# Last block of an eight-layer network: tokens handled in four parts of 16 tiles instead of two halves of 32

## The diff under test

Both expert layers of the block with two results per token (F, H) take four parts of 16 token tiles; the one with one result per token (B) keeps two halves. A part takes 2 x 16 + 8 = 40 expert tiles, so F and H have 160 tiles each. The plan is given new times: part 0 of F is routed and dispatched in the edge layer, parts 1 to 3 follow 68 us apart from the end of the edge layer; a part's side work (combine, convolution, norm, logits, routing) begins 22 us after its share of the experts' time (the last 10 us before), stretched by 1.38 except in the last; H's dispatches have ranks 2.56 us apart, the time of two sends, so that the sends of one part come in one run. A dispatch in the plan now waits for the part before. The TensorE bank used for the count of the routing and for G's aggregation gets explicit waits for its readers and is a resource of the plan. PARTS of Combine is renamed RING.

```diff
-HALVES = ((0, 32), (32, 32))
+PARTS = {1: ((0, 32), (32, 32)), 2: ((0, 16), (16, 16), (32, 16), (48, 16))}
-def half_tiles(h, top_k=2):
-    return top_k * HALVES[h][1] + SPARE
+def part_tiles(h, top_k=2):
+    return top_k * PARTS[top_k][h][1] + SPARE
...
+class SharedBank:
+    def __init__(self, bank):
+        self.bank, self.read = bank, None
+    def before_write(self, pe):
+        if self.read is not None:
+            pe.wait_ge(*self.read)
+    def read_at(self, sem, count):
+        self.read = (sem, count)
...
-        plan.add((name, step, None), "DVE", 0.7 if step == chosen + 7 else 0.55, before, rank=rank + 0.6 * step)
+        plan.add((name, step, None), "DVE", 0.6 if step == chosen + 7 else 0.4, before, rank=rank + 0.4 * step,
+                 gives="shared" if step == Route.COUNT_READ else None)
...
-    t0, n = HALVES[h]
+    t0, n = PARTS[top_k][h]
     for t in range(t0, t0 + n):
-        before = [last_step(f"r{m}{h}", route.STEPS), *after] if t == t0 else [(name, 0, t - 1)]
+        before = [last_step(f"r{m}{h}", route.STEPS), (f"d{m}{h - 1}", 0, t0 - 1), *after] if t == t0 else [(name, 0, t - 1)]
         plan.add((name, 0, t), "POOL", 1.28 * top_k, before, rank=rank + every * (t - t0))
...
+SLOW, SPREAD, BACK, NEXT, WAIT, RATE, LATE, SEND = 1.38, 2.56, -3.0, 68.0, 5.0, 2.33, 22.0, 2.56
...
-    every, slower = 6.9, 8.5
-    half_done = every * groups_of(0)[-1] + 24
-    edges_due = lambda g: every * g if g <= groups_of(0)[-1] + 1 else every * (groups_of(0)[-1] + 1) + slower * (g - groups_of(0)[-1] - 1)
+    n, w = part_tiles(0), 2.56
+    edges_due = lambda g: 7.0 * g
     plan_edges(plan, edges_due)
...
+    for h in range(parts):
+        start = edges_due(groups_of(0)[-1]) + 18 if h == 0 else edges_due(NG - 1) + BACK + NEXT * (h - 1)
+        plan_norm(plan, f"nF{h}", h, start, ("eE", 17, groups_of(h)[-1]))
+        plan_logits(plan, "F", h, lambda g: start + 2 + 2.0 * (g - first_group(h)),
+                    lambda g: [(f"nF{h}", PieceNorm.STEPS - 1, None)] + ([last_step(f"rF{h - 1}", Route.STEPS)] if h else []))
+        plan_route(plan, "F", h, start + 8)
+        plan_dispatch(plan, "F", h, start + 20, SEND)
...
-    first = sent + 3
-    middle = first + 1.28 * (2 * half[1] + half_tiles(0))
-    gated.run(half_tiles(0), first, middle)
-    plan_dispatch(plan, "F", 1, first, (middle - 6 - first) / half[1], [("dF0", 0, half[0] - 1)])
...
-    gated.run(6, middle, middle + land)
-    gated.run(beside, middle + land, middle + land + chain)
-    routed = middle + land + chain
-    left = half_tiles(1) - 6 - beside
-    end = routed + 1.28 * (2 * half[0] + left)
-    gated.run(left, routed, end)
-    plan_gated(plan, gated)
-    side(0, middle + land)
-    plan_dispatch(plan, "H", 0, routed, (end - 3 - routed) / half[0])
+    first = edges_due(NG - 1) + WAIT
+    per_tile = RATE
+    end = first + per_tile * all_tiles()
+    gated.run(all_tiles(), first, end)
+    plan_gated(plan, gated)
+    for h in range(parts):
+        g0, last = first_group(h), h == parts - 1
+        start, slow = first + per_tile * n * (h + 1) + (-10 if last else LATE), 1.0 if last else SLOW
+        plan_combine(plan, "F", h, lambda g: start + slow * 2.5 * (g - g0))
+        plan_norm(plan, f"nG{h}", h, start + slow * 10, (f"cF{h}", 4, groups_of(h)[-1]))
+        plan_convolution(plan, h, lambda g: start + slow * (14 + 4.2 * (g - g0)))
+        plan_norm(plan, f"nH{h}", h, start + slow * 30, (f"gG{h}", 12, groups_of(h)[-1]))
...
+        plan_route(plan, "H", h, start + slow * 44)
+        plan_dispatch(plan, "H", h, start + slow * 56, 2.56 if last else SPREAD)
     start = end + 6
-    routed = start + 8 + chain
-    end = routed + 2.56 * half[1]
-    gelu.run(half_tiles(0) // 2, start, routed)
-    side(1, start + 8)
-    plan_dispatch(plan, "H", 1, routed, (end - 2 - routed) / half[1])
-    gelu.run(half_tiles(1) // 2, end, end + w * half_tiles(1) // 2)
+    last = start + w * (all_tiles() // 2 + PARTS[2][-1][1])
+    gelu.run(all_tiles() // 2, start, last)
     plan_gelu(plan, gelu)
-    plan_combine(plan, "H", 0, lambda g: routed + 10 + 8.0 * g)
-    plan_combine(plan, "H", 1, lambda g: end + w * half_tiles(1) / 2 + 12 + 2.0 * (g - first_group(1)))
+    for h in range(parts):
+        plan_combine(plan, "H", h, lambda g: start + (last - start) * (h + 1) / parts + 10 + 2.5 * (g - first_group(h)))
     return plan.solve()
```

More of the change, by code:

```diff
@@ L955 @@
 REST = (slice(1, 16), slice(16, P))
-HALVES = ((0, 32), (32, 32))
-def half_tiles(h, top_k=2):
-    return top_k * HALVES[h][1] + SPARE
+PARTS = {1: ((0, 32), (32, 32)), 2: ((0, 16), (16, 16), (32, 16), (48, 16))}
+def part_tiles(h, top_k=2):
+    return top_k * PARTS[top_k][h][1] + SPARE
 def first_tile(h, top_k=2):
-    return sum(half_tiles(i, top_k) for i in range(h))
+    return sum(part_tiles(i, top_k) for i in range(h))
 def all_tiles(top_k=2):
-    return first_tile(len(HALVES), top_k)
+    return first_tile(len(PARTS[top_k]), top_k)
 EXPERTS = {
@@ L1529, in __init__ @@
     def __init__(self, sc, g_in, top_k=2):
-        n = max(n for _, n in HALVES)
-        nt = max(half_tiles(h, top_k) for h in range(len(HALVES)))
+        n = max(n for _, n in PARTS[top_k])
+        nt = max(part_tiles(h, top_k) for h in range(len(PARTS[top_k])))
         self.g_in, self.nt = g_in, nt
@@ L1594, in count @@
             pe.wait_ge(self.chosen_ready, h + 1)
[L1595 to L1598, removed]
+            self.bank.before_write(pe)
+            flat, bank = b.any_chosen[:, 0:n, :].rearrange("p t e -> p (t e)"), self.bank.bank
+            self.nc.tensor.matmul(bank[:, 0:n * E], b.tri[:, :], flat, start=True, stop=True)
+            self.nc.tensor.matmul(bank[:, n * E:2 * n * E], b.ones[:, :], flat, start=True, stop=True).then_inc(self.counted, 1)
+            self.bank.read_at(self.routed, (m.top_k + 1) * h + 1)
         return {self.CHOSEN: count}
@@ L1834, in landed @@
     def landed(self, eng, h):
-        done = sum(n for _, n in HALVES[0:h + 1])
+        done = sum(n for _, n in PARTS[self.K][0:h + 1])
         for u in range(SENDS):
@@ L1865, in of @@
         if self.word_of.get(phase) != j:
-            h = max(h for h in range(len(HALVES)) if first_tile(h, self.K) <= tile)
+            h = max(h for h in range(len(PARTS[self.K])) if first_tile(h, self.K) <= tile)
             self.eng.wait_ge(self.routed, (self.K + 1) * (h + 1))
@@ L1912, in load @@
             self.room_free(sp)
-        for h in range(len(HALVES)):
+        for h in range(len(PARTS[self.m.top_k])):
             if 2 * pair == first_tile(h, self.m.top_k):
@@ L2731, in follow, with first_group, groups_of @@
                 run(item)
[L2734 to L2739, removed]
+def first_group(h, top_k=2):
+    return PARTS[top_k][h][0] // GT
+def groups_of(h, top_k=2):
+    return range(first_group(h, top_k), first_group(h, top_k) + PARTS[top_k][h][1] // GT)
 def last_step(name, steps):
@@ L2814, in plan_gated @@
         early = lambda p, pairs, odd=1: ("xF", p, 2 * (pair - pairs) + odd)
-        half = int(t >= first_tile(1))
+        part = max(h for h in range(len(PARTS[2])) if first_tile(h) <= t)
         if t % 2 == 0:
-            landed = [("dF%d" % h, 1, None) for h in range(len(HALVES)) if t == first_tile(h)]
+            landed = [("dF%d" % h, 1, None) for h in range(len(PARTS[2])) if t == first_tile(h)]
             landed += [("eE", 15, NG - 1)] if t == 0 else []
@@ L2821, in plan_gated @@
         load, tails = ("xF", 0, 2 * pair), ("xF", 12, 2 * pair)
-        plan.add(k(13), "SP", 0.6, [k(5, GatedRun.W_SLOTS), last_step("rF%d" % half, Route.STEPS), ("eE", 15, NG - 1)], seen=3.8, rank=r[13])
+        plan.add(k(13), "SP", 0.6, [k(5, GatedRun.W_SLOTS), last_step("rF%d" % part, Route.STEPS), ("eE", 15, NG - 1)], seen=3.8, rank=r[13])
         plan.add(k(1), "PE", 0.12, [load, k(2, 1)], rank=r[1])
@@ L2845, in plan_gelu @@
         folded = [last_step("fold", FoldedAffine.STEPS)] if p == 0 else []
-        half = max(h for h in range(len(HALVES)) if first_tile(h) <= 2 * p)
-        landed = [("dH%d" % h, 1, None) for h in range(len(HALVES)) if 2 * p == first_tile(h)]
+        part = max(h for h in range(len(PARTS[2])) if first_tile(h) <= 2 * p)
+        landed = [("dH%d" % h, 1, None) for h in range(len(PARTS[2])) if 2 * p == first_tile(h)]
         plan.add(k(0), "SP", 0.45, [k(1, slots), k(10, slots)] + first + landed, seen=2.4, rank=r[0])
-        plan.add(k(11), "SP", 1.2, [k(3, GeluRun.W_SLOTS), last_step(f"rH{half}", Route.STEPS)] + folded, seen=4.0, rank=r[11])
+        plan.add(k(11), "SP", 1.2, [k(3, GeluRun.W_SLOTS), last_step(f"rH{part}", Route.STEPS)] + folded, seen=4.0, rank=r[11])
         plan.add(k(1), "PE", 0.23, [k(0), k(2, 1)] + ([("xF", 10, last)] if p == 0 else []), rank=r[1])
@@ L2903, in plan_convolution @@
         plan.add(k(5), "DVE", 0.72, [k(4), back(10, 2)], rank=r + 4.0, gives="sums")
-        plan.add(k(7), "PE", 0.9, [k(5), k(14), back(9, 1)], rank=r + 5.0)
```

(57 more changed lines are left out.)

135 lines of the change are left out of this document (59 added, 76 removed).

## The program it belongs to

```
x = x + _L2_gnn_ref(_layernorm(x), adj, ...)             # E
x = x + _L2_ffn_ref(_layernorm(x), router_w, w1, w2, w3) # F: 8 experts, top 2, silu(x w1) * (x w3), w2
x = x + _L3_gnn_ref(_layernorm(x), adj, nodemask, W, b)  # G: relu(A_norm (x W + b)) per graph
x = x + _L3_ffn_ref(_layernorm(x), gamma, ..., W2, b2)   # H: norm again, 8 experts, top 2, gelu, W2

# F (H alike): every token goes to its two best experts, weighted
logits = flat @ router_w.T
topk_probs, topk_idx = jax.lax.top_k(softmax(logits), 2)
h = silu(einsum('nc,ehc->neh', flat, w1)) * einsum('nc,ehc->neh', flat, w3)
out = einsum('ne,nec->nc', gates, einsum('neh,ech->nec', h, w2))
```

## Where the time went without the edit

| what | us |
|---|---|
| median of 3 runs | 1998.14 (1996.51 to 1999.56) |
| profiled execution, its own time | 1990.01 |
| span of that execution | 1988.2 |
| TensorE matmul busy | 1512.4 (76%) |
| VectorE / ScalarE busy | 1157.5 (58%) / 899.7 (45%) |
| Pool busy | 995.5 (50%) |
| mean granted TensorE clock, share of full | 0.871 |
| last addition of the edge layer to X | 1138.3 to 1139.4 |
| Pool instructions from 1100 to 1140, and from 1140 to 1180 us | 32 and 31 |

### Profiler output for the unedited kernel

One profiled execution on the slowest core, in us unless ns is written; L12 is line 12 of the kernel. 1 busy time (PEld: TensorE's weight loads), 2 busy tenths in 40 slices (PEclk: granted clock), 3 DMA queues, 4 the chain that ended last, 5 costly groups with the idle time before them and its releaser, 6 DMA issues.

```text
span 1988.2 us, 40979 instructions
## 1 busy us (share of the span) xinstructions
PE 1512.4 (76%) x11638; PEld 1331.7 (67%) x11638; DVE 1157.5 (58%) x3602; ACT 899.7 (45%) x2580; POOL 995.5 (50%) x999
## 2 busy tenths in 40 slices
PE   2999995599938897999676549997989756930681
PEld 1777774499837796999544448996889646830681
DVE  5899985478866875555697854334852126630423
ACT  1444443266525442444495524443754325830451
POOL 2999970767435400111000767773247752577663
PEclk9999995599978998999886659997999967975796
DMA  9970005277727512666410127886458544431864
GB/s 215 256 167 2 2 1 133 82 211 218 205 83 225 185 28 68 188 190 191 119 49 1 62 88 229 240 240 222 119 169 239 150 150 121 145 106 54 261 209 148
DMA packets 256314, 286.79 MB, mean 144 GB/s; under 512 B 53343, under 2 KB 192955, under 8 KB 254947
## 3 DMA queue, kind: packets, MB, share of 16 engines
q1 hardware_dynamic: 230419, 224.20, 41.0%
q0 software_dynamic: 25680, 59.97, 8.7%
HBM read 185.50 MB, written 82.82 MB: 135 GB/s over the span
## 4 chain that ended last, share of the span: by engine, by line
PE 20%; POOL 6%; DVE 6%; DMA 6%; issue 5%; SPq 4%; ACT 3%; DVEq 0%; POOLq 0%; ACTq 0%
PE psum L2171 6%; POOL dram_H_rows L1850 4%; PE psum L2194 3%; DMA Z_xt<-dram_H_rows 2%; PE psum L1441 2%; SPq L2295 2%; PE psum L2325 2%; POOL dram_F_result L2256 1%; PE psum L2335 1%; DMA Z_part<-dram_H_result 1%; PE psum L1433 1%; SPq L2437 1%; PE psum L1289 1%; DMA Z_part<-dram_F_result 1%; PE psum L2166 1%
## 5 line engine op out<-in xcount | busy, mean ns | idle before, releaser
L2171 PE MATMUL psum<-Z_xT,Z_wt_F 128*128 128x128 f32 (+1 forms) x1728 | 232.5, 283 | 23.5 <-DVE Z_hT L2241 12.3
L2171 PEld LDWEIGHTS psum<-Z_xT,Z_wt_F 128*128 128x128 f32 (+1 forms) x1728 | 206.6, 184 | 31.0 <-DVE Z_hT L2241 16.2
L2256 POOL DMA_INDIRECT dram_F_result<-Z_y,Z_place x144 | 144.5, 1003 | 131.7 <-ACT Z_y L2224 99.6
L1850 POOL DMA_INDIRECT dram_F_rows<-Z_XM,Z_F_rows x128 | 123.6, 966 | 161.4 <-DVE Z_F_rows L1690 121.0
L2401 POOL DMA_INDIRECT dram_H_result<-Z_y,Z_place x144 | 143.9, 999 | 120.2 <-ACT Z_y L2366 85.0
L2241 DVE TENSOR_TENSOR Z_hT<-Z_h,psum 128x384 f32<-128x384 f32 x144 | 79.7, 553 | 150.3 <-PE psum L2171 122.7
L830 POOL TENSOR_TENSOR all_X<-all_X,all_L_ffn_bo 128x128 f32<-128x128 f32 x64 | 29.1, 455 | 242.7 <-DVE D_lnb L120 242.7
L116 DVE BATCH_NORM_STATS2 all_STATS<-all_X 128x6 f32<-128x128 f32 x512 | 122.6, 284 | 35.9 <-DMA all_X<-in_x 7.7
L1850 POOL DMA_INDIRECT dram_H_rows<-Z_XM,Z_H_rows x128 | 122.7, 959 | 39.0 <-issue 38.1
L2313 PE MATMUL psum<-all_ident,Z_xt 128*128 128x128 f32 x144 | 32.7, 313 | 131.9 <-DMA Z_xt<-dram_H_rows 129.3
L2194 PE MATMUL psum<-Fw_w_down,Z_hT 128*128 (+1 forms) x864 | 121.5, 279 | 6.9 <-ACT Z_y L2224 6.8
(11 more groups left out here) (411 smaller groups left out, 4345.7 us busy)
## 6 DMA issues: line engine op xcount, KB each, us to landing
Z_wt_F<-in_L_ffn_tile SPq DMA_DIRECT2D x144, 341.0 KB
D_wt<-dram_D_weights SPq DMA_DIRECT2D x64, 514.0 KB, 3.5
B_wt<-in_L_ffn_tile SPq DMA_DIRECT2D x80, 258.0 KB
Hw_b_up<-Hw_w_up SPq DMA_DIRECT2D x144, 128.0 KB
dram_F_rows<-all_blank SPq DMA_DIRECT2D x1, 9504.0 KB, 66.7
dram_H_rows<-all_blank SPq DMA_DIRECT2D x1, 9504.0 KB, 82.0
Z_xt<-dram_F_rows SPq DMA_DIRECT2D x72, 132.0 KB
Z_xt<-dram_H_rows SPq DMA_DIRECT2D x72, 132.0 KB
```

What stands on the lines that cost most here:

```text
L1850: pool.indirect_dma_start(self.rows.rearrange("n c -> (n c)").unsqueeze(1), bass.IndirectOffsetOnAxis(ap=self.ROWS[:, t, k:k + 1], axis=0) ...
L2171: last = nc.tensor.matmul(bank[0:nf, c * P:(c + 1) * P], self.wt[t % self.W_SLOTS][:, a, f0:f0 + nf], self.xT[t % 2], start=True, stop=True)
L2256: pool.indirect_dma_start(self.result, bass.IndirectOffsetOnAxis(ap=self.place[v][:, t % 2:t % 2 + 1], axis=0), self.y[u][:, t % 2, :], No ...
```

## Forecast, written ahead of the run

Pool's row sends were taken as nearest to a limit: F's start 1150 us, 12 to first result, 680 of sends, 35 of tail give 1877; 35 of waits, then 8 and 2 for the profiled run, gave 1920 us, range 1880 to 1975.

## Timing with the edit

Faster: a run takes 2.7% less time than it did.

The changed kernel took 1942.88 us (median of 4 runs, 1936.74 to 1946.15) beside 1997.33 us for the kernel before: a ratio of 0.9725, 95% interval 0.9697 to 0.9754, or 54 us less. The profiled execution took 1936.74 us, with a span of 1935.0 us.

A forecast was written before the change was run, and what follows sets the result against it.

The forecast's parts named there:

- the mechanism: F and H experts: three parts' tiles are worked through while the fourth is convolved and routed, mostly covering waits on both sides.
- the term for the spare tiles: F and H: 144 tiles become 160 in each, charged as 32 more sends, 40 us of Pool.
- the picture of Pool as the limit: Last block: Pool issues every row send and is nearest to a limit; 544 sends, 680 us.
- the wait on TensorE's side that the prediction named: At 1780 to 1820 us Pool sends 32 dispatches and TensorE has nothing; four parts should mostly cover it.
- The early start of F: With 32 sends issued during the edge layer, F should start near 1150 us instead of about 1182 us.
- general allowance of 35 us for waits: Added to 1877 us for Pool's waits, as TensorE has more work in less time, fixed order, clock down in thin stretches.
- Two terms: Ends of Pool's sum: about 12 us from F's start near 1150 us to the first result, and 35 us of tail.
- its own terms, 1912 + 8 + 2: Forecast with waits, 1912 us; the profiled run was 8 us below the median, its span another 2; given as 1920 us.
- only way to slower: Fixed order misses real times; four handovers each stall all engines about 35 us: 2027 us; slower had chance 0.10.

## Afterwards

### Why the prediction was right, and where its sum was off

The prediction named 1920 us, in a range of 1880 to 1975 us; 1942.9 us were measured. It forecast 78 us of gain and there were 54. The direction and the mechanism held, the term for the spare tiles was too small, and the picture of Pool as the limit was incomplete.

**The main cause.** In the kernel before, TensorE stood still for 81.6 us from 1760 us on, because the rows of H's second half could only be read when all 64 of their sends had been made, and all tiles of the first half were done. TensorE's waits for H's rows were 129.3 us in all. With four parts, other parts' tiles are there to work on: these waits are 40.5 us, and the longest wait of TensorE after 1600 us is 12.3 us. This hole is the wait on TensorE's side that the prediction named, and it is the main cause of the gain. That such a hole is worth its length was shown in the kernel before: with half of those 64 sends left out the wait became 41.3 us and the kernel took 1949.0 us in place of 1993.3 us, 44 us less. Closing it took two things, tiles of another part to work on and results sent between the dispatches: before, ten results of the first half stood behind the 64 sends, and ScalarE waited 82.4 us for a result buffer. Neither was enough alone in the runs: four parts with nearly unbroken runs of dispatches took 2015.7 us, and two halves under the new plan, with results between most dispatches of H, took 2026.3 us, though that kernel also began F behind more sends. Both are slower than the kernel before.

**The early start of F.** The prediction had F start 32 us earlier, near 1150 us, since 32 sends can be made inside the edge layer, while the 64 before ran past its end. It started 49 us earlier (1132.9 us against 1182.4 us). The 32 sends were made by 1097.2 us, and F's first load waited only for the edge layer's last addition, which came at 1132.8 us and not near 1140 us. (The 64 sends before began at 1094.2 us, not near 1103 us as the prediction had it.) With the first 32 sends held back until the edge layer's end, the kernel took 1976.2 us, so the early start is worth 33 us. That kernel, with F's start where it was before, was 19 us faster than the kernel before.

**The spare tiles: the term that was mis-sized.** The change rounds four parts up to whole tiles where it rounded two, 160 tiles for 144 in each layer. The prediction charged the 32 tiles with their sends only, 40 us. It worked out TensorE's part, some 34 us for F's 16 tiles and at most as much for H's, but gave it no term of its own beside a general allowance of 35 us for waits. With 64 more spare tiles the kernel took 2060.3 us, 117 us more, 1.83 us for each. At that price the 32 tiles cost 59 us. That is 19 us above the 40 us charged, in a forecast that was 23 us too low; as other terms were off too, it does not explain the 23 us by itself. It takes the price to be the same for the first 32 tiles as for the next 64, which no run shows.

**Pool as the limit.** The prediction took Pool as nearest to a limit and summed its sends (544 at 1.25 us, 680 us), with 35 us of waits. There were 544 sends, at 1.28 us, 695 us. But Pool still waited 79 us for results. The waits were 44 us over the allowance and the sends 15 us over their sum. Two terms went the other way: Pool's sending began at 1142 us where the prediction counted from 1162 us, and from its last send to the end it was 18 us and not 35 us. Together, 1142 + 695 + 79 + 18 = 1934 us, close to the measured span of 1935.0 us. The misses add up to 59 us one way and 37 us the other, so that the sum came this near is in part luck. The prediction also rounded: its own terms, 1912 + 8 + 2, give 1922 us and not 1920 us. That an extra tile costs more than an extra send (1.83 against 1.28 us) shows that what makes the results, through TensorE, ScalarE and VectorE, binds for part of the time.

**The account.** The early start gives 33 us and the spare tiles take 59 us. For the net of 54 us the handovers must then have given 80 us. This is a difference, not a measurement. TensorE waits 89 us less for H's rows and 22 us more behind H's results (27.5 against 5.7 us), 67 us net; no run assigns the other 13 us.

**The new times of the plan.** They are not what gained. With two halves under them the kernel took 2026.3 us, 31 us slower than before. The 81.6 us hole did not return there: TensorE's waits for H's rows were 43.1 us in all, about as in the changed kernel. In its place TensorE stood for 52.3 us at the handover before, when F was finished and neither the second half's convolution nor H's first rows were ready, and at F's start Pool made 96 dispatch sends before the first result. So this run shows that the new times alone gain nothing and that a handover of halves leaves a hole somewhere in this plan. It does not price the parts, and it leaves open what a better order of two halves would give.

**One run of sends.** The change is described as sending each part's dispatch in one run. Its plan never did so: one or two result sends follow most pairs of dispatch sends. When H's runs were made nearly unbroken (30 of 32 sends) and most of F's, the kernel took 2015.7 us, 73 us slower, and TensorE waited 32.9 us for F's result buffers where it had waited 5.1 us. With the dispatches spread out more than in the change, two results to a pair, it took 1923.8 us, 19 us faster than the change. So the gain did not come from runs of sends: where they were made, they cost time. The prediction did not rest on the one run: it counted sends, not their order. The order is worth 92 us between the two kernels at the ends. The prediction's only way to slower was that the fixed order misses the real times at the handovers, 140 us for the four; the order of sends within a part was not in it.

### What to carry to other kernels

When one stage may start only after a whole block has been handed over, look for the single long wait of the busiest engine behind that handover. Here it was worth its length, and smaller blocks, with results sent between the dispatches, closed it. Then look whether the hole has only moved to another handover. Price the rounding that smaller blocks add (here a part's 8 spare tiles) on every engine that a tile passes, best by a run with more of them: the engine that looks like the limit gives only a lower bound. Where one engine serves two streams, try how they alternate: here an unbroken run of dispatches filled the result buffers, and two results to two dispatches was the best of the three orders that were run.

### What the runs showed of the hardware

An indirect send of 128 rows occupied Pool for 0.96 us (dispatch) or 0.98 to 1.00 us (result) in the median, and with work in hand the next followed 0.30 us later, in unbroken runs of 30 as in mixed ones: 1.26 to 1.30 us a send. Its rows landed 2.3 us after the issue at the least, 3.2 us in the median of H's dispatches in the changed kernel. The Trainium skill, page "DMA: Bandwidth & Descriptors", section "Anatomy of one DMA — SWDGE (gpsimd) path", gives about 2.0 us fixed for a DMA issued by GpSimd plus bytes / 436e3. For 128 rows of 520 bytes that is 2.15 us, an estimate from that page; the trace's least, 2.3 us, is close to it, and the median of 3.2 us lies above it. The issue slot, 1.26 us, and not the landing sets the rate, as sends overlap.

TensorE's clock fell in the holes: 0.50 was granted in the window without matmuls from 1780 us before (the lower of the two levels, 1.2 GHz), and 0.62 in the changed kernel's thinnest window. After the hole of 81.6 us eight matmuls of H took 1.91 us where they had taken 1.06 us ahead of it. This fits the Trainium skill, page "TensorE: Matmul & The Clock Gate", section "What's actually happening", which calls the throttled clock the default that activity releases. Halving the hole gained 44 us for 40.3 us less of waiting; the clock may account for the rest, but no run separates it.
